# Block 0's context keys and values: two full-precision passes of 96 rows, or five split passes of 128 rows

## The chip, the cores and the metric

The kernel runs on all 8 cores of one Trainium2 chip. Each core handles 4 of the 32 sequences and nothing crosses between cores. The time is device microseconds of the slowest core, lower is better.

## What is computed

Two transformer blocks run one after the other on `x` of 32 x 100 x 256. Each has self attention, cross attention to a context of 361 tokens with 192 features, and an MLP. The part that matters here is block 0's cross attention, cut from the reference:

```python
ctx = text_embed @ W_ctx + b_ctx        # (361 x 192) @ (192 x 256)
q = _heads(h2 @ W_q)
k = _heads(ctx @ W_k)                   # 16 heads of 16
v = _heads(ctx @ W_v)
out = _attend(q, k, v)
x = x + (out @ W_out + b_out)
```

Nothing stands between `W_ctx` and `W_k` or `W_v`, so the kernel multiplies the weights with each other first. These folded weights, 192 x 256 each, are then applied to the context. All data is float32.

## The kernel before

One program is written out per engine: PE (TensorE) multiplies, ACT (ScalarE) takes exponentials and many evictions, DVE (VectorE) takes maxima and other evictions, POOL (GpSimd) rotates keys and queries, spreads the softmax sums and subtracts, SP issues the loads.

The frame of the order is 160 attention **groups**, block 0 before block 1 with some overlap. A self group is four heads of one sequence, a cross group one head. At every even n, PE runs the scores of groups n and n+1, the transposes of n-2 and n-1, then all dense steps that `TIMETABLE` puts into slots n and n+1, then the value products of n-4 and n-3. ACT, DVE and POOL go through the same slots in the same order. `TIMETABLE` is a table of numbers, and so are `LOADS` (order of the first loads on SP's queue) and `ACT_COPIES` (which transposed probabilities ACT copies; DVE copies the rest). A `!` in the table puts the later engines' part of a step into the same slot, not the next. All steps are `kind/block/sequence/part`, sequences `a` and `b` are pairs (0,1) and (2,3).

Kinds that the text speaks of:
- `mod0a`, `mod0b`, `mod1`: the modulation vectors, many products with 4 columns. `foldb`: the same with one column, for the folded biases.
- `foldk`, `foldv`: the folded weights, 4 products of 256 columns each, and one ACT eviction.
- `st`, `nm`, `t`: layer-norm statistics, normalised tokens, their transposes. `q`, `k`, `v`, `q2`: projections.
- `ck/0/s/i`: context keys of sequence s, chunk i of 128 features; `cv/0/s/0` and `cv/0/s/1`: context values of token chunks 0, 1 (128 tokens) and 2 (105 tokens).
- `ws`: block 1's context weights split into a rounded high part (ACT) and the rest (POOL). `ct`: block 1's context, transposed and split.
- `hot`: one product of constants with 256 columns; its result is never read.
- `r1`, `n1`, `o1`, `bias`: softmax sums spread over the features, features scaled, output projection, its bias; `r2`, `n2`, `o2` the same for cross attention.

In block 0, `ck` and `cv` contract over 192 features in CC = 2 chunks of KC = 96 rows, in float32:

```python
return accumulate(ps[:, 0:M], [(w0["ck"][:, c, i * P:(i + 1) * P], ctxT[:, s % 2, c]) for c in range(CC)])
```

Block 1 does the same contraction with operands split into a high and a low part of the rounded type `F32R`: `split_products` gives five products of 128 rows, namely high x high, high x low and low x high over the first 128 features, and two over the other 64 features, with high and low stacked in 128 rows. Block 1 keeps its split context in `ctx_split`; block 0 does not use that buffer.

## Time and profile before

| what | value |
|---|---|
| median of 3 runs | 461.09 us (459.89 to 515.68) |
| profiled execution, its own time | 462.56 us |
| span of its slowest core (core 3) | 460.5 us |
| spans of the 8 cores | 454.7 to 460.5 us |
| PE / ACT / DVE / POOL busy on core 3 | 94% / 62% / 62% / 43% |

The span runs from the first to the last instruction of the core, and 2.1 us of the profiled execution lie outside it. The profile page and the answers below are of core 3. A float32 product leaves two matmul records, an `F32R` product leaves one. "PEclk" is the granted clock of TensorE as a share of 2.4 GHz, so 0.50 is the lower level of 1.2 GHz.

### The profile page before, as it was taken

Reading aid. Unit: us, or ns where it says so; the run is one execution under the profiler, and the core shown is the slowest. Engines: PE = TensorE matmul, PEld = TensorE weight load, DVE = VectorE, ACT = ScalarE, POOL = GpSimd, SP = SyncE. Lnnn points to the kernel's source line nnn. Section 1 sums busy time; section 2 is a strip of 40 time slices with the busy share of each in tenths; the row PEclk is TensorE's granted clock in tenths of the full one; section 3 lists DMA queues with packets and bytes.
Section 4 is the critical chain, followed back from the end, with each engine's and each line's share of the span. In section 5 each row is a group of like instructions: output and inputs, shape, how many; then the busy total and the mean of one; then the engine's idle time right before and its main releaser. Section 6 shows DMA issues by size and latency. Waiting matters only on the chain.

```text
span 460.5 us, 10317 instructions; the slowest of 8 cores (454.7 to 460.5 us)
## 1 busy us (share of the span) xinstructions
PE 431.0 (94%) x3544; PEld 344.3 (75%) x3544; DVE 283.8 (62%) x733; ACT 286.7 (62%) x938; POOL 196.3 (43%) x234
## 2 busy tenths in 40 slices
PE   3998899999999896998998999999989999999997
PEld 3886687677678774777786878688778887887786
DVE  2344625667652573586887367578789885858731
ACT  1167855577675644845677465686594679678632
POOL 3102013063520288241866529756528845554210
PEclk9989968899999999999999999999999999999999
DMA  7970000952200000301000050000010000000000
GB/s 196 318 248 11 2 2 22 338 191 59 72 22 0 2 1 0 125 3 34 1 2 1 1 191 27 8 2 2 1 33 1 3 1 1 1 1 1 19 2 19
DMA packets 11062, 22.65 MB, mean 49 GB/s; under 512 B 4016, under 2 KB 7328, under 8 KB 9604
## 3 DMA queue, kind: packets, MB, share of 16 engines
q1 hardware_dynamic: 10448, 21.58, 15.2%
q8 instruction: 30, 0.49, 0.4%
q10 hardware_dynamic: 564, 0.41, 0.3%
q14 instruction: 20, 0.16, 0.1%
HBM read 21.58 MB, written 0.41 MB: 48 GB/s over the span
## 4 chain that ended last, share of the span: by engine, by line
PE 71%; DVE 10%; ACT 8%; issue 4%; POOL 4%; DMA 2%; ACTq 0%; POOLq 0%; DVEq 0%
PE dense L1235 42%; PE score L1431 10%; PE turned L1445 9%; PE features_out L1494 8%; ACT arena L986 5%; DVE arena L1032 2%; POOL arena L775 2%; POOL arena L774 2%; DMA arena<-in_x 2%; DVE arena L1105 1%; PE dense L1306 1%; PE dense L1363 1%; DVE arena L1058 1%; DVE arena L1140 1%; DVE arena L1171 1%
## 5 line engine op out<-in xcount | busy, mean ns | idle before, releaser
L1235 PE MATMUL dense<-arena 128*128 128x200 f32 (+9 forms) x928 | 199.7, 366 | 11.5 <-DMA arena<-in_wada 7.9
L1235 PEld LDWEIGHTS dense<-arena 128*128 128x128 f32 (+4 forms) x928 | 152.8, 191 | 37.6 <-issue 14.6
L986 ACT ACTIVATE arena<-score,arena 100x361 f32<-100x361 f32 (+1 forms) x256 | 113.2, 463 | 46.6 <-DVE arena L1032 46.0
L1032 DVE TENSOR_REDUCE arena<-score 100x1 f32<-100x361 f32 (+1 forms) x160 | 78.9, 534 | 44.7 <-PE score L1431 44.1
L774 POOL TENSOR_TENSOR arena<-arena 128x361 f32<-128x361 f32 (+1 forms) x56 | 60.7, 1084 | 65.1 <-DVE arena L1107 62.6
L1445 PE MATMUL turned<-arena 100*128 100x100 f32 (+2 forms) x512 | 63.4, 262 | 0.0
L1445 PEld LDWEIGHTS turned<-arena 100*128 100x128 f32 (+2 forms) x512 | 49.3, 147 | 18.0 <-issue 16.5
L775 POOL TENSOR_TENSOR arena<-arena 128x361 f32<-128x361 f32 (+1 forms) x56 | 59.8, 1069 | 4.4
L986 ACT ACTIVATION_READ_ACCUMULATOR arena<-score,arena 100x1 f32 x256 | 54.7, 213 | 0.0
L996 ACT COPY arena<-turned 128x300 f32<-128x300 f32 (+1 forms) x77 | 33.0, 428 | 33.4 <-PE turned L1445 33.3
L1494 PE MATMUL features_out<-arena 128*64 128x100 f32 (+5 forms) x1024 | 51.9, 255 | 0.0
L1431 PE MATMUL score<-kc,q_split 64*100 64x362 f32 x384 | 47.7, 353 | 3.4 <-ACT arena L986 2.8
L762 POOL TENSOR_TENSOR arena<-arena 100x1 f32<-100x1 f32 (+1 forms) x28 | 17.6, 629 | 77.3 <-DVE arena L1063 76.6
L1494 PEld LDWEIGHTS features_out<-arena 128*64 128x64 f32 (+5 forms) x1024 | 41.8, 124 | 11.2 <-issue 7.4
L1105 DVE TENSOR_TENSOR arena<-arena 128x361 f32<-128x361 f32 (+1 forms) x56 | 36.4, 649 | 14.6 <-ACT arena L834 13.7
L790 POOL COPY arena<-arena 100x512 f32<-100x512 f32 (+1 forms) x24 | 13.9, 580 | 71.6 <-DVE arena L1053 41.1
L834 ACT ACTIVATE arena<-dense 128x361 f32<-128x361 f32 (+1 forms) x56 | 27.3, 495 | 21.6 <-DVE kc L1184 11.9
L1431 PEld LDWEIGHTS score<-kc,q_split 64*100 64x100 f32 x384 | 26.8, 162 | 18.1 <-ACT arena L986 9.1
L1171 DVE TENSOR_TENSOR arena<-dense,arena 100x256 f32<-100x256 f32 x40 | 16.8, 421 | 35.5 <-PE dense L1235 35.3
L1040 DVE COPY arena<-turned 128x300 f32<-128x300 f32 (+1 forms) x83 | 37.5, 476 | 0.4 <-PE turned L1445 0.2
L1235 PE MATMUL dense<-ctx_split,ck_split 128*128 128x362 f32 x160 | 33.4, 345 | 0.9 <-DVE ctx_split L1155 0.4
L1235 PE MATMUL dense<-cv_split,ctx_split 128*128 128x512 f32 (+1 forms) x120 | 33.1, 409 | 0.0
(73 smaller groups left out, 434.6 us busy)
## 6 DMA issues: line engine op xcount, KB each, us to landing
arena<-in_w_f SPq DMA_DIRECT2D x4, 1024.0 KB, 11.0
arena<-in_ctxT SPq DMA_DIRECT2D x4, 270.8 KB, 9.6
arena<-in_wmod SPq DMA_DIRECT2D x1, 1024.0 KB, 10.8
arena<-in_wada SPq DMA_DIRECT2D x1, 1024.0 KB, 9.8
arena<-in_w_q SPq DMA_DIRECT2D x1, 1024.0 KB, 9.3
arena<-in_w_k SPq DMA_DIRECT2D x1, 1024.0 KB, 11.6
arena<-in_w_v SPq DMA_DIRECT2D x1, 1024.0 KB, 14.6
arena<-in_w_o SPq DMA_DIRECT2D x1, 1024.0 KB, 15.9
```

The costliest lines, as they stand in the source:

```text
L774: then_wait(nc.gpsimd.tensor_tensor(runs, runs, repeat(cos[:, 0:n], shape), ALU.mult))
L775: nc.gpsimd.tensor_tensor(dst, dst, swapped[:, ri % ROPE_SLOTS, 0:reps * n], ALU.add).then_inc(pool_done, 1)
L834: return nc.scalar.activation(dst, dense_bank(step)[:, 0:reps * n], ACT.Copy, scale=SCALE[1] if kind in ("q", "q2") else 1.0)
L986: ins = nc.scalar.activation(prob[:, n % PROBS, k * keys:(k + 1) * keys], score[0:N, n % SCORE_BANKS, k * keys:(k + 1) * keys], ACT.Exp, b ...
L996: nc.scalar.copy(probT[0:p, n % TURNED_PROBS, 0:width], turned[0:p, n % TRANSPOSE_BANKS, 0:width])\
L1032: nc.vector.tensor_reduce(negmax[:, n % PROBS, 0:heads], score[0:N, n % SCORE_BANKS, 0:heads * keys].rearrange("p (h k) -> p h k", h=heads ...
L1040: nc.vector.tensor_copy(probT[0:p, n % TURNED_PROBS, 0:width], turned[0:p, n % TRANSPOSE_BANKS, 0:width])\
L1105: then_wait(nc.vector.tensor_tensor(sw.rearrange("p (r n) -> p r n", n=n), dst.rearrange("p (r n) -> p r n", n=n), repeat(sin[:, 0:n], [P, ...
L1235: mm = nc.tensor.matmul(out_, stationary, moving, start=(n == 0), stop=(n == len(pairs) - 1))
L1431: mm = nc.tensor.matmul(acc, query, key, start=start, stop=stop)
L1445: mm = nc.tensor.transpose(turned[0:mn, n % TRANSPOSE_BANKS, t * N:(t + 1) * N], prob[:, n % PROBS, m0:m0 + mn], ident[0:N, 0:N])
L1494: mm = nc.tensor.matmul(acc, vals, probs, start=start, stop=stop)
```

## The change

1. `foldk` and `foldv` are laid out as 128 + 64 features (the 64 twice, by a second load of 64 columns of `wctxT`). ACT evicts the rounded high part, DVE writes the low part in two subtractions.
2. A new step `cs` splits block 0's context into `ctx_split`: ACT casts 128 x 722 elements to the high part, POOL subtracts for the low part. `ctx_split` is one buffer, so `cs` of sequence s waits on ACT for PE's last `ck`/`cv` of sequence s-1.
3. `ck` and `cv` of block 0 become five `F32R` products each, 362 and 256 columns wide.
4. Each block 0 context is loaded by 4 DMAs instead of 1; the load of sequence s >= 2 waits for POOL's `cs` of s-2 instead of PE's last use.
5. `TIMETABLE`, `LOADS` and `ACT_COPIES` have new numbers. The hot products go from 4 to 8 (before in slots -1, 59, 77, 77; now in -1 twice, 29, 41, 62, 66, 76, 77).

```diff
-ENGINES = {... "foldk": "LA", "foldv": "LA", "foldb": "LD",
+ENGINES = {... "foldk": "LAD", "foldv": "LAD", "foldb": "LD", "cs": "AP",
...
-    wada cols factor_ctx ident factor_v factor_k w0_co w0_qk wmod sin w0_v ctx0_0 w0_cq w0_o wada_rest w0_f1
-    w0_f2 rows cos ctx0_1
+    factor_k cols wada sin ident factor_ctx factor_v w0_cq cos w0_qk w0_v ctx0_0 wmod wada_rest ctx0_1 w0_f2
+    rows w0_co w0_f1 w0_o
...
+                    for dst, src in context0_parts(s):
+                        load(dst, src, f"ctx0_{s}")
...
+                    elif kind == "cs":
+                        pool.wait_ge(act_done, ACTS[step])
+                        nc.gpsimd.tensor_tensor(ctx_split[:, 1, :, 0:M], ctxT[:, s % 2], ctx_split[:, 0, :, 0:M], ALU.subtract)\
+                          .then_inc(pool_done, 1)
...
+                    if kind == "cs":
+                        _, L, s, i = step
+                        act.wait_ge(loaded[f"ctx0_{s}"], 16 * 4)
+                        if s:
+                            act.wait_ge(dense_ready, max(LIN["cv", 0, s - 1, 1], LIN["ck", 0, s - 1, CW[0] - 1]))
+                        return nc.scalar.copy(ctx_split[:, 0, :, 0:M], ctxT[:, s % 2])
...
-                        return nc.scalar.copy(dst, ps[0:KC, 0:CC * D].rearrange("p (c n) -> p c n", c=CC))
+                        return nc.scalar.copy(split[:, 0:CC + 1:CC], ps[:, 0:CC * D].rearrange("p (c n) -> p c n", c=CC))
...
+                        nc.vector.tensor_tensor(split[:, 1], ps[:, 0:D], split[:, 0], ALU.subtract)
+                        return nc.vector.tensor_tensor(split[REST:P, CC], ps[REST:P, D:2 * D], split[REST:P, CC], ALU.subtract)
...
-                        return accumulate(ps[:, 0:M], [(w0["ck"][:, c, i * P:(i + 1) * P], ctxT[:, s % 2, c]) for c in range(CC)])
+                        return accumulate(ps[:, 0:MR], split_products(split_columns(foldk_split, slice(i * P, (i + 1) * P)),
+                                                                      split_context(slice(0, MR))))
...
-                            mm = accumulate(ps[0:mn, k * D:(k + 1) * D],
-                                            [(ctxT[:, s % 2, c, m0:m0 + mn], w0["cv"][:, c]) for c in range(CC)])
+                            mm = accumulate(ps[0:mn, k * D:(k + 1) * D], split_products(split_context(slice(m0, m0 + mn)),
+                                                                                        split_columns(foldv_split, slice(0, D))))
```

What the new tables do at the start of PE's program. Before (the first product group is `mod0a`, 128x256 a hot product, 128x1 `foldb`, 96x256 a fold, 128x200 `q` and `k`):

```order
L1235 MATMUL dense<-arena 128x4 x8
L1265 MATMUL dense<-arena 128x256
L1306 MATMUL dense<-arena 128x100 x4
L1235 MATMUL dense<-arena 128x1 x8
L1235 MATMUL dense<-arena 96x256 x4
L1235 MATMUL dense<-arena 128x200 x8
L1235 MATMUL dense<-arena 100x256 x2
L1431 MATMUL score<-arena 100x100 x8
L1306 MATMUL dense<-arena 128x100 x4
L1235 MATMUL dense<-arena 96x256 x4
L1235 MATMUL dense<-arena 128x4 x16
```

The same place of the changed kernel:

```order
L1289 MATMUL dense<-arena 128x256
L1259 MATMUL dense<-arena 128x4 x8
L1331 MATMUL dense<-arena 128x100 x4
L1289 MATMUL dense<-arena 128x256
L1259 MATMUL dense<-arena 128x256 x8
L1259 MATMUL dense<-arena 128x200 x8
L1259 MATMUL dense<-arena 128x1 x8
L1458 MATMUL score<-arena 100x100 x8
L1259 MATMUL dense<-arena 100x256 x2
L1259 MATMUL dense<-arena 128x4 x16
```

Both folds (128x256 x8) now stand ahead of `q` and `k`, `foldb` behind them, one hot product ahead of everything and one behind the first transposes.

Around `mod0b` (128x4 x16) in slots 12 to 15, PE before (100x256 is `v` or half of `o1`; 128x361 is `ck`):

```order
L1235 MATMUL dense<-arena 100x256 x2
L1235 MATMUL dense<-arena 128x4 x16
L1235 MATMUL dense<-arena 100x256 x2
L1306 MATMUL dense<-arena 128x100 x4
L1235 MATMUL dense<-arena 128x361 x2
L1363 MATMUL dense<-arena 128x100 x2
L1235 MATMUL dense<-arena 128x200 x4
```

And now:

```order
L1259 MATMUL dense<-foldv_split,ctx_split 128x256 x10
L1259 MATMUL dense<-arena 100x256 x2
L1259 MATMUL dense<-arena 128x4 x16
L1259 MATMUL dense<-arena 100x256 x2
L1259 MATMUL dense<-foldv_split,ctx_split 105x256 x5
L1259 MATMUL dense<-arena 100x256 x2
L1331 MATMUL dense<-arena 128x100 x4
L1521 MATMUL features_out<-arena 32x100 x8
L1458 MATMUL score<-arena 100x100 x8
L1472 MATMUL turned<-arena 100x100 x8
L1259 MATMUL dense<-arena 128x200 x4
L1259 MATMUL dense<-ctx_split,foldk_split 128x362 x5
```

All value products of sequence 0 now lie around `mod0b`, and sequence 1's first `ck` (last row) follows `q2` instead of standing in slot 6. On ACT the second context split (CAST) stands there between the value evictions (105x8x16) and `v`'s (100x8x16):

```order
L958 COPY arena<-dense 128x8x16 x3
L941 COPY arena<-dense 100x8x16 [waits part_ready,dense_ready]
L941 COPY arena<-dense 100x8x16
L958 COPY arena<-dense 105x8x16 [waits dense_ready]
L958 COPY arena<-dense 105x8x16
L868 CAST ctx_split<-arena 128x2x361 [waits dense_ready,ctx0_1_loaded]
L941 COPY arena<-dense 100x8x16 [waits part_ready,dense_ready]
```

The cast is new in ACT's queue, and the evictions of `v` and of the next transposes stand behind it.

## Rows read from the trace of the kernel before

**Rows 1.** The page: busy time by engine, and the chain by engine.
```profile
PE 431.0 (94%) x3544; PEld 344.3 (75%) x3544; DVE 283.8 (62%) x733; ACT 286.7 (62%) x938; POOL 196.3 (43%) x234
...
PE 71%; DVE 10%; ACT 8%; issue 4%; POOL 4%; DMA 2%; ACTq 0%; POOLq 0%; DVEq 0%
```

**Rows 2.** Stretches: their length, then PE, PEld, DVE, ACT, POOL busy us (x), PEclk, DMA share, GB/s.
```profile
5.00:10.00 5.00, 2.13 (x10) 2.16 (x11) 0.64 (x7) 0.00 (x0) 0.33 (x2) 1.00 1.02 291
...
30.00:35.00 5.00, 5.00 (x39) 4.80 (x39) 3.22 (x13) 2.02 (x10) 0.00 (x0) 0.66 0.46 122
...
60.00:70.00 10.00, 10.00 (x41) 8.22 (x41) 1.41 (x7) 3.85 (x16) 0.55 (x1) 0.57 0.01 2
...
80.00:90.00 10.00, 9.32 (x89) 6.81 (x88) 5.79 (x16) 5.40 (x19) 0.91 (x2) 0.83 0.98 320
...
160.00:180.00 20.00, 17.41 (x118) 12.93 (x117) 11.70 (x27) 10.08 (x34) 17.02 (x15) 1.00 0.00 1
```

**Rows 3.** Timeline of PE: start us, us, what.
```profile
53.14 1.91 PE L1235 MATMUL dense<-arena 96*128 96x256 f32 x8
54.98 0.56 PE L1494 MATMUL features_out<-arena 100*32 100x100 f32 x16
...
95.66 1.41 PE L1235 MATMUL dense<-arena 96*128 96x361 f32 x4
97.00 0.74 PE L1431 MATMUL score<-kc,q_split 64*100 64x362 f32 x6
...
224.68 1.08 PE L1235 MATMUL dense<-ctx_split,ck_split 128*128 128x362 f32 x5
225.60 1.32 PE L1235 MATMUL dense<-cv_split,ctx_split 128*128 128x512 f32 x5
226.75 0.99 PE L1235 MATMUL dense<-ctx_split,ck_split 128*128 128x362 f32 x5
```

**Rows 4.** Groups of PE by form, 24 to 110 us: busy us, mean ns, idle before.
```profile
L1235 PE MATMUL dense<-arena 128*128 128x4 f32 x64 | 7.9, 260 | 0.0
```

**Rows 5.** The hot products' group, whole span.
```profile
L1265 PE MATMUL dense<-arena 128*128 128x256 f32 x8 | 3.0, 469 | 0.0
```

**Rows 6.** Groups of ACT, POOL and DVE by form: busy us, mean ns, idle before.
```profile
L871 ACT CAST kc<-arena 128x361 fp32r<-128x361 f32 x32 | 16.0, 508 | 1.7 <-POOL arena L775 1.7
L848 ACT CAST ck_split<-arena 128x512 fp32r<-128x512 f32 x4 | 2.4, 626 | 0.0
...
L774 POOL TENSOR_TENSOR arena<-arena 128x361 f32<-128x361 f32 x32 | 32.7, 1023 | 34.7 <-DVE arena L1107 33.6
L801 POOL TENSOR_TENSOR ck_split<-arena,ck_split 128x512 fp32r<-128x512 f32 x2 | 2.6, 1277 | 0.2
...
L1171 DVE TENSOR_TENSOR arena<-dense,arena 100x256 f32<-100x256 f32 x40 | 16.8, 421 | 35.5 <-PE dense L1235 35.3
```

**Rows 7.** The start, in order of time.
```profile
7.87 3.55 PE L1235 MATMUL dense<-arena 128*128 128x4 f32 x16 [7.87 <-DMA arena<-in_wada]
...
9.88 0.43 DVE L1058 BATCH_NORM_STATS2 arena<-arena 100x6 f32<-100x256 f32 x1 [0.72 <-DMA arena<-in_x]
...
10.63 0.42 DVE L1058 BATCH_NORM_STATS2 arena<-arena 100x6 f32<-100x256 f32 x1
...
12.88 0.90 PE L1306 MATMUL dense<-arena 100*128 100x100 f32 x4 [0.40 <-DVE arena L1140]
...
17.07 0.16 DVE L1124 COPY arena<-dense 128x4 f32<-128x4 f32 x1 [4.34 <-PE dense L1235]
...
20.64 0.58 ACT L877 COPY arena<-dense 96x512 f32<-96x512 f32 x1 [5.35 <-PE dense L1235]
22.00 2.01 DVE L1203 SCALAR_TENSOR_TENSOR arena<-dense,arena 128x800 f32<-128x800 f32 x2 [2.81 <-PE dense L1235]
...
24.25 0.95 PE L1431 MATMUL score<-arena 64*100 64x100 f32 x16
```

**Rows 8.** What reads and writes `ctx_split`: min/median/max ns.
```profile
L1155 DVE TENSOR_TENSOR ctx_split<-arena,ctx_split x8: 520/534/1209, 213.7 to 388.9; 128x361 fp32r<-128x361 f32 x8
```

More of the change, by code:

```diff
@@ L90, in group_heads @@
     return [2 * c + parity for c in range(part * SELF_HEADS, (part + 1) * SELF_HEADS)]
-ENGINES = {"hot": "L", "silu": "A", "mod0a": "LD", "mod0b": "LD", "mod1": "LD", "foldk": "LA", "foldv": "LA", "foldb": "LD",
+ENGINES = {"hot": "L", "silu": "A", "mod0a": "LD", "mod0b": "LD", "mod1": "LD", "foldk": "LAD", "foldv": "LAD", "foldb": "LD", "cs": "AP",
            "st": "DP", "nm": "D", "bias": "P", "t": "LA", "v": "LA", "cv": "LA",
@@ L127 @@
 TIMETABLE = """
-  -1: silu st/0/1/0 st/0/0/0 nm/0/1/0 mod0a nm/0/0/0 hot/0/2/0 t/0/a/0 foldb st/0/3/0 st/0/2/0 nm/0/3/0 foldv
-      q/0/a/0 k/0/a/0 r1/0/0/0 v/0/0/0 nm/0/2/0
-   0: t/0/b/0 bias/0/3/0 bias/0/0/0
-   1: foldk mod1
-   2: k/0/b/0
-   4: v/0/1/0
-   5: q/0/b/0 bias/0/1/0
-   6: ck/0/1/0
-   7: bias/0/2/0 n1/0/0/0! v/0/2/0 b1/0/0/0
-   8: o1/0/0/0 st/0/0/1 ck/0/0/0!
-   9: r1/0/1/0
-  10: n1/0/1/0 nm/0/0/1 b1/0/1/0 r1/0/2/0 cv/0/0/0
-  11: bias/0/0/1
-  12: o1/0/1/0 st/0/1/1 mod0b v/0/3/0 nm/0/1/1 t/0/a/1
@@ L277 @@
- 169: f1/1/d/0
- 170: f1/1/d/1
- 171: bias/1/3/2
- 173: f2/1/3/0
- 175: f2/1/3/1
+  -1: st/0/1/0 st/0/0/0 st/0/3/0 nm/0/0/0 st/0/2/0 nm/0/1/0 hot/0/1/0 silu r1/0/0/0 mod0a t/0/a/0 hot/0/4/0 foldk!
+      bias/0/3/0 foldv! q/0/a/0 k/0/a/0 foldb nm/0/2/0 nm/0/3/0
+   0: cs/0/0/0 bias/0/0/0 v/0/0/0
+   1: mod1 t/0/b/0
+   2: bias/0/1/0 k/0/b/0
+   3: bias/0/2/0
+   4: q/0/b/0
+   5: n1/0/0/0
+   6: v/0/1/0
+   7: b1/0/0/0 ck/0/0/0
+   8: o1/0/0/0 st/0/0/1 nm/0/0/1 r1/0/1/0
+   9: r1/0/2/0 bias/0/0/1
@@ new lines @@
+  10: ck/0/0/1 n1/0/1/0!
+  11: b1/0/1/0
+  12: cv/0/0/0 o1/0/1/0 mod0b v/0/2/0 cv/0/0/1 cs/0/1/0 st/0/1/1
+  13: nm/0/1/1 v/0/3/0 t/0/a/1 qs/0/0/0
+  14: q2/0/a/0!
+  15: ck/0/1/0! cv/0/1/0 cv/0/1/1 n1/0/2/0!
+  17: r1/0/3/0 qs/0/0/1
+  19: b1/0/2/0 n1/0/3/0!
+  21: o1/0/2/0
+  22: b1/0/3/0 st/0/2/1
+  24: o1/0/3/0
+  25: st/0/3/1 qs/0/1/0 ws/1/0/0 bias/0/3/1
+  26: nm/0/2/1
+  27: nm/0/3/1
+  29: ck/0/1/1 hot/0/6/0 bias/0/1/1 ws/1/0/1! cs/0/2/0
+  30: r2/0/0/0
+  31: qs/0/1/1 t/0/b/1
+  33: q2/0/b/0
@@ new lines @@
+  34: n2/0/0/0
+  35: bias/0/2/1
+  36: b2/0/0/0
+  37: ck/0/2/0!
+  38: o2/0/0/0 st/0/0/2
+  39: ws/1/0/2
+  40: ws/1/0/3 cv/0/2/0 bias/0/0/2
+  41: hot/0/3/0 nm/0/0/2
+  43: cv/0/2/1
+  44: qs/0/2/0 ws/1/0/4
+  45: ws/1/0/5!
+  46: qs/0/2/1 r2/0/1/0 cs/0/3/0
+  47: ck/0/2/1
+  48: ws/1/0/6!
+  49: n2/0/1/0
+  50: ck/0/3/0
+  51: b2/0/1/0
+  52: o2/0/1/0 st/0/1/2
+  54: nm/0/1/2
+  55: cv/0/3/0 t/0/a/2
+  56: f1/0/a/0 bias/0/1/2 f1/0/a/1 f1/0/a/2 f1/0/a/3 f2/0/0/0 f2/0/0/1 st/1/0/0 f2/0/1/0
+  57: ws/1/0/7 f2/0/1/1 nm/1/0/0 st/1/1/0
@@ new lines @@
+  77: hot/0/0/0 nm/1/1/1 ct/1/0/0 t/1/a/1
+  78: ct/1/0/1 q2/1/a/0
+  79: q2/1/a/1 nm/0/2/2
+  81: ck/1/0/0
+  82: qs/1/0/0
+  83: bias/1/1/1 ck/1/0/1
+  85: ks/1/0/0! cv/1/0/0 ck/1/0/2
+  86: ks/1/0/1!
+  87: r2/0/3/0 ck/1/0/3
+  88: cv/1/0/1
+  89: ks/1/0/2 qs/1/0/1! cv/1/0/2
+  90: cst/1/1/0 ck/1/0/4! n2/0/3/0
+  91: q2/1/a/2! ks/1/0/3 b2/0/3/0
+  92: o2/0/3/0 ck/1/0/5 cv/1/0/3
+  93: st/0/3/2 cv/1/0/4 ks/1/0/4 bias/0/3/2
+  94: ks/1/0/5 qs/1/0/2 nm/0/3/2
+  95: ck/1/0/6! ck/1/0/7 q2/1/a/3 t/0/b/2
@@ L1122, in dense_step @@
                         return adaptive_gains(ps)
+                    if kind in ("foldk", "foldv"):
+                        dve.wait_ge(act_done, ACTS[step])
+                        split, ps = foldk_split if kind == "foldk" else foldv_split, dense_bank(step)
+                        nc.vector.tensor_tensor(split[:, 1], ps[:, 0:D], split[:, 0], ALU.subtract)
+                        return nc.vector.tensor_tensor(split[REST:P, CC], ps[REST:P, D:2 * D], split[REST:P, CC], ALU.subtract)
                     if kind == "foldb":
@@ L1252, in free_bank @@
                             return
-                        if "A" in engines_of(last) and last[:2] not in (("ck", 0), ("q2", 0)):
+                        if "A" in engines_of(last) and last[:2] not in (("ck", 0), ("q2", 0)) and last[0] not in ("foldk", "foldv"):
                             pe.wait_ge(act_done, ACTS[last])
```

268 lines of the change are left out of this document (112 added, 156 removed), and 6 rows, old and new, of the table ACT_COPIES.

## The prediction

> **What bounds the kernel now.** I read the page first: PE is busy 94% of the span and holds 71% of the chain that ended last, against 10% for DVE and 8% for ACT [rows 1]. So a microsecond of PE work taken out is worth most of a microsecond, unless something else ends late at that place. The stretches show where: from 160 to 180 us PE is busy 17.4 of 20 us while POOL is busy 17.0, the rotations of block 1's first keys and queries, and PE there only fills in [rows 2]. The stretches also show the granted clock: 1.00 nearly everywhere, but 0.66 at 30 to 35 us, 0.57 at 60 to 70 us and 0.83 at 80 to 90 us [rows 2]. The first two follow the 4-column products of `mod1` and `mod0b`. The work there runs at 1.2 GHz for part of the time, at twice the price. The sum is made against the profiled execution, 462.56 us with a span of 460.5 us. The median of the runs is 461.09 us, so I subtract the same sum from the median.
>
> **Keys (8 steps).** A `ck` step before is two float32 products, four records. At full clock it begins at 95.66 us and the scores behind it at 97.00 us: 1.34 us. Block 1's step of the new form, five products of 362 columns, takes 224.68 to 225.60 us: 0.92 us [rows 3]. Saved 0.42 us x 8 = 3.4 us.
>
> **Values (12 token chunks).** Eight records of 256 columns take 53.14 to 54.98 us, 1.84 us, so 0.23 us each [rows 3]. A sequence has 12 records: 2.76 us. The new form has 15 products of 256 columns, and no such product is in the trace. From above, one costs no more than one of 362 columns, 0.92 / 5 = 184 ns. From below, no less than a 4-column product that has to load 128 columns of weights, 7.9 us / 64 = 123 ns [rows 4]. The 512-column one takes (226.75 - 225.60) / 5 = 230 ns, so the line through 230 and 184 ns gives 151 ns at 256 columns, between the two bounds, and I take that: 15 x 0.151 = 2.27 us. Saved 0.49 us x 4 = 2.0 us, with bounds 0 and 0.91 x 4 = 3.7 us. Both together: 5.4 us less PE work, bounds 3.4 and 7.1.
>
> The Trainium skill, FP8 and Floating Point Precision, section TensorE Precision Notes, counts a true float32 product as 4 passes through the array. Its TensorE: Matmul & The Clock Gate, section Back-to-back issue gap, gives N / 2.4 + 2.5 ns for a warm product of N columns. As an estimate from that page a 256-column product of the new form costs 109 ns, and the values would save (2.76 - 1.64) x 4 = 4.5 us instead of 2.0. The trace disagrees at the wider form: 184 ns for 362 columns, where that formula has 153 [rows 3].
>
> **What of it does not reach the end.** (a) Two of sequence 3's four steps lie in slots 59 to 62, in the stretch where POOL's rotations set the pace [rows 2]. They save 0.42 + about 0.2 = 0.6 us there, for nothing. (b) Sequences 0 and 1 lie in block 0's self groups, where ACT has long queues of exponentials. There I let a quarter of 2.7 us be lost, 0.7 us. So 5.4 becomes 4.1 us.
>
> **The start.** Here the tables change more than the arithmetic. Before, PE waits 7.87 us for `wada`, has its transposes at 12.88 us, then `foldb`, `foldv`, `q`, `k`, and scores at 24.25 us [rows 7]. Now three things happen. First, `wada` stands behind `factor_k` on SP's queue, 256 KB; at the 291 GB/s that the cores' DMA moves from 5 to 10 us [rows 2] this is 0.9 us. The transposes wait for x, normalised, in any case, and `mod0a` (3.4 us) would end at 12.2 us, so this is covered. Second, DVE does the statistics of sequences 3 and 2 before the second `nm`: 10.63 - 9.88 = 0.75 us each, 1.5 us, of which the waits of before hide about 0.6. The transposes come 0.9 us later. Third, PE's order. `foldv`'s 8 records took 17.07 to 20.64 us, 3.5 us, while 8 records of 256 columns take 1.84 us later [rows 3, 7]. So PE ran there at half pace, and before it `foldb` took 3.5 us for 16 records of one column, while 4-column ones later take 123 ns, 2.0 us for 16 [rows 4, 7]. Now `foldk` comes first (3.5 us at half pace), then `foldv` (1.9), `q` and `k` (1.4 each: 20.6 to 22.0 us for the first), `foldb` at full pace (2.0). With 13.8 us for the transposes, 0.7 for them and 1.2 for the hot product at half pace (0.75 us is the average of four [rows 5]), scores come at 13.8 + 0.7 + 1.2 + 3.5 + 1.9 + 2.8 + 2.0 = 25.9 us, with both folds done. Before it was 24.25 us with a fold of 1.9 us left: 26.15 us. I call the start 0, with bounds of -2 (the hot product and `foldk` bring the fast clock earlier) and +2 us (the second fold is slow too).
>
> **Hot products.** Eight of them took 3.0 us in records, so 4 products at 0.75 us [rows 5]. In place of 3 beyond the start there are 6. Those at 62 and 66 fall into the POOL-bound stretch and cost nothing. Those at 29 and 41 cost up to 0.6 us each at full clock: +1.2 us.
>
> **The splitting.** ACT's cast of 722 columns: 508 ns at 361 and 626 at 512 make 0.78 ns a column, so 626 + 210 x 0.78 = 0.79 us, four times 3.2 us. POOL's subtraction: 1023 ns at 361 and 1277 at 512 make 1.7 ns a column, so 1.6 us, or 1.8 at 2.5 ns a column; four times 7 us. DVE's fold parts: 4 at 421 ns, 1.7 us [rows 6]. What hides them: POOL is 43% busy and idle for most of the time where `cs` stands. ACT's four casts lie in stretches where PE has the next dense steps. The closest one is `cs/0/1`: it waits on ACT for PE's value products behind `mod0b`, and behind it in ACT's queue stand the evictions of `v` and `t`, for which PE's `q2` waits. PE has `v`, `t`, value products, scores and transposes in between, four records of `v` at 0.23 us, 0.5 of `t`, 0.56 of value products [rows 3], 0.95 of scores [rows 7] and as much of transposes, 3.9 us; ACT needs 0.8 for the cast and an estimated 2.7 us, at some 0.4 us an instruction, for the evictions of `cv`, `v` and `t`: 3.5 us. `ck/0/1/0` needs POOL's 1.75 us too, but has `q2`'s 1.4 us as further cover. I take 0, and up to 1 us for each of the four if the cover is gone. DVE's fold parts end under `foldb`, since `q`'s eviction (2.0 us) would be done at about 23.6 us.
>
> **Loads.** Four context DMAs in place of one add 90 KB to each context and three more issues each on SP's queue. `w0_o` comes last, and DMA is at half load between 30 and 35 us [rows 2], so it lands near 35 us; the first `o1` stands in slot 8. `rows` lets POOL wait, and `cs/0/0` stands behind it, but its key step is in slot 7. I cost the loads at 0; without the cover, a late `rows` would stall PE's first `ck`.
>
> The Trainium skill, GPSIMD Engine Reference, section Specifications, says that GpSimd shares its way to SBUF with VectorE, in contention with VectorE's instructions of two SBUF inputs. This speaks against putting 7 us more on POOL. A row that may show it: the same kind of subtraction on DVE takes 520 ns at the least and 1209 at the most [rows 8]. By that row each `cs` could lengthen one or two DVE steps by 0.7 us; as DVE is 10% of the chain, this adds under 1 us, and I leave it in the range.
>
> **Sum:** -4.1 + 0 + 1.2 + 0 = -2.9 us, so 461.1 - 2.9 = 458.2 us (459.7 for an execution like the profiled one).
>
> **Rivals.** (1) *The clock is the gain.* At 30 to 35, 60 to 70 and 80 to 90 us, core 3 loses 0.34 x 5 + 0.43 x 10 + 0.17 x 10 = 7.7 us to the lower clock [rows 2]. The hot products and another order around `mod1` and `mod0b` could keep the clock up, and the value products now stand on both sides of `mod0b`. Half of it back gives 458.2 - 3.9 = 454.3 us, all of it 450.5. Against it: `mod0b`'s sixteen 4-column products still stand in one piece, and `foldb`'s one-column products moved closer to `mod1`. (2) *The splits become the wait* (the slower side). ACT does `cs` in order, so ACT cannot begin the next evictions until PE has finished the last `ck`/`cv` of the sequence before, and PE's next `ck` waits for ACT's 0.8 and POOL's 1.75 us. If PE's cover is missing, each of sequences 1 to 3 pays up to 2.6 us, 7.7 in all: 458.2 + 7.7 = 465.9 us. It decides against the change from 2.9 / 3 = 1.0 us a sequence. For it: ACT is the busy engine in block 0's self groups. Against it: 3.9 us of cover for 3.5 of work at the tightest place. (3) *It saves the keys alone.* At 184 ns per 256-column product the values save nothing; 5.4 becomes 3.4, of which 2.4 arrives; with 1.2 for the hot products and 1 on the start, this is 460.9 us, no change. (4) *The tables.* The rest of the order is new as well, with about 21 us of PE idle outside the first wait (460.5 - 431.0 - 7.9) to be won or lost, which I can't sum; it widens every case by 4 us either way.
>
> **How the numbers follow.** The forecast case 50%, rival 1 20%, rival 2 13%, rival 3 17%. A measurement tells about 2%, 9.2 us here, from no change. Faster by more than that means below 451.9 us: half of rival 1 and a little of the forecast's tail, 0.14. Slower by more means above 470.3 us: rival 2 with the tables against it, 0.07. The range takes in the halves of rivals 1 and 2: 450 to 466 us.
>
> **What would show it.** `ck` of block 0 at 0.92 us and `cv`'s products at about 151 ns each; PE busy 3 to 5 us less; first scores near 26 us; no waits of PE for POOL's `ctx_split` row or ACT's cast; the granted clock low after `mod1` and `mod0b` as before. I am wrong if the clock row at 60 to 70 us reads about 1.00, if PE waits for the split, or if stalls in block 1, which the change leaves alone but for the tables, move by more than 3 us.

## The result and the profile after

| | before | after |
|---|---|---|
| median of 13 runs each | 460.29 us | 461.85 us |
| ratio after / before, 95% interval | | 1.0031 [1.0019, 1.0043] |
| profiled execution, its own time | 462.56 us | 461.85 us |
| spans of the cores in it | 454.7 to 460.5 us | 454.7 to 460.1 us |

The change costs 0.3%, 1.4 us, where the forecast was a gain of 2.9 us. The time of 461.85 us lies inside the forecast range, and it is within the 2% that count as no change, but it moved the other way and the interval excludes a gain. Executions in which one die ran at a visibly lower clock throughout are left out of every ratio and mean below.

The page of the changed kernel (core 4), busy time by engine and the chain by engine, answers to [rows 1]:

```profile
PE 427.0 (93%) x3572; PEld 348.5 (76%) x3572; DVE 282.8 (61%) x730; ACT 292.1 (63%) x949; POOL 204.3 (44%) x237
...
PE 77%; ACT 9%; POOL 5%; DVE 4%; issue 3%; DMA 2%; SPq 0%; POOLq 0%; ACTq 0%; DVEq 0%
```

PE does 4.0 us less work and the span is only 0.4 us shorter. Averaged over the eight cores of the two profiled executions up to 455 us, PE is busy 5.8 us less and idle 5.8 us more (26.3 us before, 32.1 now; slow products count as busy time, so this holds changes of the clock too). That is the whole puzzle: the work is gone and the end is where it was.

The new products, by form, over the span of core 4 (busy us, mean ns of one, idle before; the first three are new, the last two answer to [rows 4, 5] but cover the whole span):

```profile
L1259 PE MATMUL dense<-ctx_split,foldk_split 128*128 128x362 f32 x40 | 9.6, 373 | 0.0
...
L1259 PE MATMUL dense<-foldv_split,ctx_split 128*128 128x256 f32 x40 | 5.6, 287 | 0.0
...
L1259 PE MATMUL dense<-foldv_split,ctx_split 128*105 128x256 f32 x20 | 4.2, 346 | 0.2 <-DVE queries L1215 0.2
...
L1259 PE MATMUL dense<-arena 128*128 128x4 f32 x80 | 12.0, 286 | 7.0 <-DMA arena<-in_wada 7.0
...
L1289 PE MATMUL dense<-arena 128*128 128x256 f32 x16 | 6.3, 492 | 1.2 <-DVE arena L1230 1.2
```

A mean of one matmul here includes the pipeline, so what a step costs is read from the distance between starts. The timeline of PE on core 2, start us, us, what, against [rows 3]:

```profile
113.83 1.08 PE L1259 MATMUL dense<-ctx_split,foldk_split 128*128 128x362 f32 x5
114.84 1.23 PE L1521 MATMUL features_out<-arena 128*32 128x100 f32 x24
...
127.75 1.42 PE L1259 MATMUL dense<-foldv_split,ctx_split 128*128 128x256 f32 x10
129.05 0.53 PE L1331 MATMUL dense<-arena 100*128 100x100 f32 x4
```

This key step takes 113.83 to 114.84, 1.01 us, against the 1.34 of [rows 3]. These ten value products take 127.75 to 129.05, 1.30 us, 130 ns each. What all of them take is added up further below.

The stretches of core 4 (length, then PE, PEld, DVE, ACT, POOL busy us, PEclk, DMA share, GB/s), against [rows 2], with one more at the end:

```profile
30.00:35.00 5.00, 5.00 (x35) 4.59 (x35) 3.21 (x13) 2.75 (x13) 0.00 (x0) 0.52 0.90 263
60.00:70.00 10.00, 10.00 (x84) 8.75 (x84) 3.49 (x12) 5.98 (x27) 2.15 (x2) 0.83 0.01 2
80.00:90.00 10.00, 8.75 (x97) 6.29 (x97) 8.22 (x22) 7.07 (x23) 2.37 (x4) 1.00 0.96 311
160.00:180.00 20.00, 17.50 (x120) 12.96 (x118) 11.90 (x28) 9.54 (x33) 17.68 (x16) 1.00 0.21 72
120.00:130.00 10.00, 8.46 (x71) 6.55 (x69) 4.87 (x12) 6.73 (x21) 5.32 (x6) 0.83 0.21 55
```

The granted clock at 60 to 90 us went up (0.57 and 0.83 before; 0.83 and 1.00 now), at 30 to 35 us it went down (0.66 before, 0.52 now), and a low one appears at 120 to 130 us, where the kernel before had 1.00. It isn't on one core alone. "Clock loss" below is the length of a stretch times (1 - PEclk), mean of the eight cores of the profiled executions, in us; "idle" is PE's:

```
            clock loss        PE idle
            before  after     before  after
24 to 56    2.54    2.31      2.04    3.65
56 to 100   3.44    0.45      1.93    3.55
100 to 160  0.00    2.78      2.20    6.65
160 to 220  0.45    2.42      5.94    5.59
220 to 455  0.00    0.20      6.22    4.69
```

So the loss behind `mod0b` nearly went, and more came back between 100 and 220 us, where the kernel before had hardly any. Of the new idle time 4.5 us lie from 100 to 160 us and 3.2 us before that; behind 160 us PE is idle 1.9 us less. One execution each is compared here. The one of the kernel before ends at 457.4 us in the mean of its cores, 0.9 us above the mean of its 66 executions below, with about 1 us more clock loss; the changed kernel's is an average one. Leads read from these traces are to be taken with that much doubt.

**Where the lead was lost.** Pair i is the scores of groups 2i and 2i+1, which PE runs together. Their start, changed kernel less kernel before, mean of eight cores: first pair -0.75 us, group 16 -3.99, group 48 -3.84, group 56 -1.67, group 64 +0.95. In the slots below 48, and below 52 as well, both tables hold the same steps of PE but for the second hot product of the start and those in 29 and 41, so the leads at groups 48 and 52 can be compared: 3.8 us arrive at group 48, and 1.4 are left at group 52. From there on the tables put dense work into other slots, and the pairs of the two kernels compare only roughly. From the start of pair 24 to that of pair 26 the kernel before takes 5.61 us on every core, with PE idle for 0.21; the changed kernel takes 8.02 in the mean, with 2.02 idle and 0.85 of clock loss. Three places show the loss on core 2. PE of the changed kernel:

```profile
116.67 0.75 PE L1472 MATMUL turned<-arena 100*128 100x100 f32 x6
119.12 0.39 PE L1390 MATMUL dense<-arena 100*128 100x100 f32 x2 [1.71 <-POOL arena L798]
...
145.03 0.75 PE L1472 MATMUL turned<-arena 100*128 100x100 f32 x6
148.28 0.53 PE L1331 MATMUL dense<-arena 100*128 100x100 f32 x4 [2.51 <-DVE arena L1166]
148.65 1.07 PE L1259 MATMUL dense<-ctx_split,foldk_split 128*128 128x362 f32 x5
149.65 2.21 PE L1521 MATMUL features_out<-arena 128*32 128x100 f32 x24
151.80 1.23 PE L1458 MATMUL score<-kc,q_split 64*100 64x362 f32 x6
```

and of the kernel before:

```profile
148.07 0.62 PE L1265 MATMUL dense<-arena 128*128 128x256 f32 x2
148.53 1.03 PE L1235 MATMUL dense<-arena 96*105 96x256 f32 x4
150.74 0.53 PE L1306 MATMUL dense<-arena 100*128 100x100 f32 x4 [1.19 <-DVE arena L1140]
151.20 1.23 PE L1494 MATMUL features_out<-arena 128*32 128x100 f32 x24
152.36 0.74 PE L1431 MATMUL score<-kc,q_split 64*100 64x362 f32 x6
```

The wait at 119.12 us is `n2/0/1`'s for the spread sums of `r2/0/1` (POOL, L798). The transposes of block 1's first tokens (`t/1/a/0`) wait for DVE's normalised tokens in both. Before, a hot product and part of `cv/0/3` stood ahead of them in slot 59; now nothing does, and 1.19 us of waiting are 2.51, on every core. About 1 us of either wait is DVE's step itself, which runs beside a split of block 1's weights (`ws`) on POOL. DVE and POOL of the changed kernel:

```profile
144.81 0.40 DVE L1166 TENSOR_SCALAR arena<-arena 100x256 f32<-100x256 f32 x1
146.76 1.38 DVE L1166 TENSOR_SCALAR arena<-arena 100x256 f32<-100x256 f32 x1
...
146.73 1.26 POOL L809 TENSOR_TENSOR cv_split<-arena,cv_split 64x512 fp32r<-64x512 f32 x1
```

The same normalisation takes 0.40 us alone and 1.38 beside POOL's subtraction. It does so on all cores and in the kernel before too, so it is no part of the difference; no run moved that `ws` away. Behind the wait the same 24 feature products take 2.21 us instead of 1.23 and six scores 1.23 instead of 0.74: the lower clock. And POOL's rotations, which pace the stretch up to 178 us, start no earlier than before. The first one, of the kernel before, and after:

```profile
157.25 1.30 POOL L774 TENSOR_TENSOR arena<-arena 128x400 f32<-128x400 f32 x1 [6.81 <-DVE arena L1107]
```

```profile
157.18 1.31 POOL L782 TENSOR_TENSOR arena<-arena 128x400 f32<-128x400 f32 x1 [9.19 <-DVE arena L1127]
```

### The profile page after: what moved, and what is told of

Read it like the earlier page. It is cut to its first block, busy times and chain, and to the rows that moved or that the text cites. A ratio compares the mean times of both kernels' runs of the same rounds, so it can differ in the third digit from the quotient of the medians.

```text
span 460.1 us, 10409 instructions; the slowest of 8 cores (454.7 to 460.1 us)
## 1 busy us (share of the span) xinstructions
PE 427.0 (93%) x3572; PEld 348.5 (76%) x3572; DVE 282.8 (61%) x730; ACT 292.1 (63%) x949; POOL 204.3 (44%) x237
## 4 chain that ended last, share of the span: by engine, by line
PE 77%; ACT 9%; POOL 5%; DVE 4%; issue 3%; DMA 2%; SPq 0%; POOLq 0%; ACTq 0%; DVEq 0%
PE dense L1259 44%; PE score L1458 11%; PE turned L1472 9%; PE features_out L1521 8%; ACT arena L1006 7%; POOL arena L783 2%; POOL arena L782 2%; DMA arena<-in_wada 2%; DVE arena L1052 1%; PE dense L1390 1%; PE dense L1331 1%; ACT arena L913 1%; PE dense L1289 1%; DVE arena L1166 1%; PE dense L1368 0%
## 5 line engine op out<-in xcount | busy, mean ns | idle before, releaser
L1259 PE MATMUL dense<-arena 128*128 128x200 f32 (+6 forms) x848 | 175.7, 359 | 8.9 <-DMA arena<-in_wada 7.0
L1259 PEld LDWEIGHTS dense<-arena 128*128 128x128 f32 (+1 forms) x848 | 138.9, 191 | 29.8 <-issue 14.6
L1016 ACT COPY arena<-turned 128x300 f32<-128x300 f32 (+1 forms) x84 | 36.1, 431 | 35.5 <-PE turned L1472 35.1
L798 POOL COPY arena<-arena 100x512 f32<-100x512 f32 (+1 forms) x24 | 15.7, 652 | 70.8 <-DVE arena L1073 55.5
L1125 DVE TENSOR_TENSOR arena<-arena 128x361 f32<-128x361 f32 (+1 forms) x56 | 37.1, 663 | 15.0 <-ACT arena L847 14.7
L1060 DVE COPY arena<-turned 128x300 f32<-128x300 f32 (+1 forms) x76 | 34.3, 476 | 0.0
```

Of the source, the lines that this page charges most:

```text
L1016: nc.scalar.copy(probT[0:p, n % TURNED_PROBS, 0:width], turned[0:p, n % TRANSPOSE_BANKS, 0:width])\
L1060: nc.vector.tensor_copy(probT[0:p, n % TURNED_PROBS, 0:width], turned[0:p, n % TRANSPOSE_BANKS, 0:width])\
L1125: then_wait(nc.vector.tensor_tensor(sw.rearrange("p (r n) -> p r n", n=n), dst.rearrange("p (r n) -> p r n", n=n), repeat(sin[:, 0:n], [P, ...
L1259: mm = nc.tensor.matmul(out_, stationary, moving, start=(n == 0), stop=(n == len(pairs) - 1))
```

## Experiments

Each ratio is to the kernel before, run beside it on the same chip. The other columns are made from the n executions of each kernel, in us, since each lists the span and the mean granted clock of its cores; the 66 of the kernel before are from the three chips of the experiments, where the mean of its cores is 456.4, 456.5 and 456.6 us. "Clock loss" is span times (1 - clock); "low" is the share of core spans with a clock of 0.981 or less.

```
                             n   ratio to before [95%]      slowest  mean of     clock   mean less  low
                                                            core     8 cores     loss    clock loss
before                       66                             458.58   456.48      5.43    451.0       5%
after                        10  1.0031 [1.0019, 1.0043]    459.80   457.05      7.72    449.3      48%
e1_f32_new_tables             8  1.0062 [1.0037, 1.0088]    461.50   458.75      7.63    451.1      53%
e2_split_old_tables           6  1.0288 [1.0251, 1.0325]    471.87   468.68     13.90    454.8      96%
e3_no_extra_hots              6  1.0012 [0.9978, 1.0046]    459.38   456.55      8.55    448.0      73%
e5_double_split               8  1.0080 [1.0052, 1.0109]    462.46   459.19      9.85    449.3      69%
e6_hybrid                     9  1.0009 [0.9985, 1.0032]    459.29   455.81      4.99    450.8      19%
e7_hybrid_no_hots            11  1.0034 [1.0018, 1.0050]    459.84   456.93      6.80    450.1      40%
e8_fill                      12  1.0043 [1.0014, 1.0072]    460.41   456.94      9.21    447.7      73%
e9_..._mended                 6  1.0212 [1.0184, 1.0240]    468.17   465.37     11.58    453.8      90%
e10_spread_first              6  1.0066 [1.0045, 1.0087]    462.07   458.97      9.20    449.8      63%
e11_spread_first_fill        11  1.0023 [1.0003, 1.0043]    459.82   455.93      6.31    449.6      36%
```

"Mean less clock loss" isn't the time at a full clock, as a slow stretch can lie under a wait. But within the kernels with the new tables, whole or in part, a core that lost 1 us more to the clock ended 0.8 to 1.0 us later, so it is a fair guide. The standard error of the mean of 8 cores is 0.05 us for before, 0.1 to 0.4 for the others, so differences of half a microsecond between two variants aren't clear of noise.

**1. The tables without the arithmetic.** The kernel before, float32 products kept, with the new `LOADS`, `TIMETABLE` (less `cs`) and `ACT_COPIES`:

```diff
-  12: o1/0/1/0 st/0/1/1 mod0b v/0/3/0 nm/0/1/1 t/0/a/1
+  12: cv/0/0/0 o1/0/1/0 mod0b v/0/2/0 cv/0/0/1 st/0/1/1
...
-  59: hot/0/1/0 cv/0/3/1 t/1/a/0
+  59: nm/1/1/0 t/1/a/0 ck/0/3/1
```

> The new tables with the old arithmetic: four f32 records per key step, no context split, old loads of the context. Measured so far: the change is 1.003 of before. Theory A (the saved products were filler): the new tables cost little by themselves, and where PE waits in the changed kernel the longer f32 products fill the wait; ratio to before 1.000 to 1.006 (460 to 463 us), with PE idle about 26 us and not 32. Theory B (the tables are worse by themselves and the arithmetic is worth its 5 us): ratio 1.012 to 1.016 (466 to 468 us).

Measured 1.0062 [1.0037, 1.0088], at the upper edge of theory A's range and far from B's. In the mean of the cores, the tables, their four added hot products included, cost 458.75 - 456.48 = 2.3 us, and the clock loss rose by 2.2 of them. The arithmetic in these tables is then worth 457.05 - 458.75 = -1.7 us, all of it in work and waits, as the clock loss hardly differs (7.63 and 7.72). PE is idle for 28.1 us up to 455 us, against 26.3 before and 32.1 in the changed kernel: the split products take 4.0 us of busy time away from this kernel, and the waits around them grow by as much. At group 48 this kernel led the one before by 0.6 us and the changed one by 3.8, so 3.2 us of the arithmetic get that far and 1.7 to the end. They are lost at once: from pair 24 to pair 26 this kernel takes 6.56 us, with 1.06 idle and no clock loss on any core, and the changed one 8.02, so its lead over this kernel is 1.7 us at group 52 already. By group 24 this kernel even led the one before by 2.3 us, so what the tables cost lies behind. PE on core 2 has the wait for the spread here as well, so it belongs to the tables:

```profile
119.76 0.75 PE L1447 MATMUL turned<-arena 100*128 100x100 f32 x6
121.57 0.39 PE L1365 MATMUL dense<-arena 100*128 100x100 f32 x2 [1.06 <-POOL arena L792]
```

**2. The arithmetic with the old tables.** All of the changed kernel, with the tables of before and `cs` placed as these allow:

```diff
-   6: ck/0/1/0
+   6: ck/0/0/0
...
-  13: ck/0/0/1! n1/0/2/0 q2/0/a/0!
-  14: cv/0/0/1 cv/0/1/0 qs/0/0/0
+  13: n1/0/2/0 q2/0/a/0!
+  14: cv/0/0/1 cs/0/1/0! qs/0/0/0
+  16: ck/0/1/0!
...
+  18: cv/0/1/0
...
-  48: ck/0/3/0!
-  50: n2/0/1/0 ws/1/0/6
+  46: cs/0/3/0!
+  50: ck/0/3/0! n2/0/1/0 ws/1/0/6
```

> The five split products of 128 rows with the tables of before. Moved is only what the one split buffer forces: sequence 0's second key step from slot 13 to 8 and its first to 6, sequence 1's first keys from 6 to 16 and first values from 14 to 18, sequence 3's first keys from 48 to 50; the splits stand in slots 0, 14, 30 and 46. Theory A: most of the 5 to 6 us of PE work turns into waits here too; ratio 0.996 to 1.001. Theory B: the saving arrives, ratio 0.988 to 0.992 (455 to 457 us).

Measured 1.0288, the worst of all and outside both theories' ranges, since a third thing decided. POOL of core 2 and then PE:

```profile
76.15 1.58 POOL L813 TENSOR_TENSOR ctx_split<-arena,ctx_split 128x722 fp32r<-128x722 f32 x1 [15.84 <-ACT ctx_split L868]
77.81 1.79 POOL L820 TENSOR_TENSOR q_split<-queries,arena 128x400 fp32r<-128x400 f32 x2
```

```profile
79.69 1.22 PE L1458 MATMUL score<-kc,q_split 64*100 64x362 f32 x6 [6.14 <-issue]
80.85 1.57 PE L1472 MATMUL turned<-arena 100*100 100x100 f32 x8
82.12 1.86 PE L1259 MATMUL dense<-ctx_split,foldk_split 128*128 128x362 f32 x5
```

POOL stood 15.84 us at the head of its queue for ACT's cast of sequence 1, and the split of the queries (L820), for which PE's first cross scores wait, stood behind it. The releaser reads "issue", but PE starts at 79.69, right where L820 ends (77.81 + 1.79). Then the clock is low. This is the forecast's rival 2, dear where the split is placed badly. So the run doesn't tell what the arithmetic is worth in the old tables.

**3. Without the added hot products.** The changed kernel less those in slots 29, 41, 62 and 66:

```diff
-  29: ck/0/1/1 hot/0/6/0 bias/0/1/1 ws/1/0/1! cs/0/2/0
+  29: ck/0/1/1 bias/0/1/1 ws/1/0/1! cs/0/2/0
...
```

> The changed kernel without the hot products in slots 29, 41, 62 and 66, 0.5 to 0.6 us of PE each. If they are plain cost: 1.2 us faster than the changed kernel (ratio to before 1.000 to 1.001), since those at 62 and 66 lie in a wait. If they fill waits: no difference, 1.003. If they hold the clock: 1 to 4 us slower (1.005 to 1.012), with more stretches of granted clock below 1.00 between 90 and 180 us.

Measured 1.0012 [0.9978, 1.0046]. The profiled execution was 1.2 us earlier than the changed kernel's from group 80 on; the mean of the cores over all executions fell 0.5 us, made of 1.3 us less work and waiting and 0.8 us more clock loss. That fits a plain cost, and the case that they hold the clock (1 to 4 us slower without them) is out. But the fall of 0.5 us has a standard error of 0.3, so neither the cost nor its two parts are clear of noise.

**4. The splits doubled.** Each `cs` gets a second ACT copy and a second POOL subtraction of 600 columns whose result is not used:

```diff
+                        then_wait(nc.gpsimd.tensor_tensor(twice[:, 1], ctxT[:, s % 2, :, 0:300], ctxT[:, s % 2, :, 61:361], ALU.subtract))
...
+                        nc.scalar.copy(twice[:, 0], ctxT[:, s % 2, :, 0:300])
```

> The changed kernel with a second ACT copy (600 columns) and a second POOL subtraction (600 columns) ahead of each of the four context splits, their results unused: some 0.7 us more on ACT and 1.3 us more on POOL, each four times. If the splits are hidden: within 0.5 us of the changed kernel, 1.002 to 1.005 of before. If they are the wait that ate the gain: 3 to 8 us slower than the changed kernel, 1.010 to 1.020.

Measured 1.0080, 2.1 us over the changed kernel in the mean of the cores, between the two expected cases (under 0.5 us, and 3 to 8), and all of it is clock loss (7.72 to 9.85). PE of core 2:

```profile
122.54 1.85 PE L1262 MATMUL dense<-ctx_split,foldk_split 128*128 128x362 f32 x5 [1.30 <-ACT cv_split L863]
124.32 1.95 PE L1524 MATMUL features_out<-arena 128*32 128x100 f32 x24
```

The start at 122.54 is where POOL's split ends (it starts at 120.85 and takes 1.58: 122.43), so the releaser printed isn't the cause. In the changed kernel the same split ended at 119.15 + 1.59 = 120.74 and PE began at 120.84, with no wait counted before it: hidden with nothing to spare. One exposed wait of 1.3 us here is followed by slow products, 1.85 us where 1.07 is usual and 1.95 where 1.23 is.

**5. The new tables before slot 48, the old ones behind.** `ck/0/3/0` goes from slot 48 to 50, behind its split in 46:

```diff
-  48: ck/0/3/0!
-  50: n2/0/1/0 ws/1/0/6
+  50: ck/0/3/0 n2/0/1/0 ws/1/0/6
```

> Split products throughout; the new tables for slots below 48, the old ones from 48 on (the same steps lie on either side of slot 48 in both tables; only three hot products are renamed, and sequence 3's first key step goes from 48 to 50). In the traces the changed kernel's scores are 3.8 us ahead at group 48 and level at the end. If the second half of the new tables loses the lead: ratio to before 0.990 to 0.994 (456 to 458 us). If the lead is lost whatever the table, because the chain around block 0's MLP and POOL's rotations set the time there: ratio 0.999 to 1.003.

Measured 1.0009 [0.9985, 1.0032], the ratio of the second case. Its mechanism, the rotations, did not show: in the profiled execution the lead of 3.9 us at group 48 became 2.0 at group 52, was 2.6 at group 56, and stayed near 2.4 to the end, but over nine executions the mean of the cores is only 0.7 us below before. The cores of that execution:

```profile
core 0: 453.4 us, clock 0.996
core 1: 453.9 us, clock 0.995
core 2: 456.1 us, clock 0.989
core 3: 453.4 us, clock 0.996
core 4: 452.9 us, clock 0.996
core 5: 455.6 us, clock 0.985
core 6: 456.3 us, clock 0.989
core 7: 458.3 us, clock 0.985
```

The program is the same on each. Cores at 0.996 end at 453 us, and the time is core 7's. Over all executions 20 of 72 core spans are below 454 us, against 4 of 528 of the kernel before. But 6 of the 9 executions have a core at 0.981 or less, against 21 of 66 before (10 of 10 in the changed kernel), and that core sets the time.

**6. The same without the hot products of slots 29 and 41.**

```diff
-  41: hot/0/3/0 nm/0/0/2
+  41: nm/0/0/2
```

> The hybrid without the hot products in slots 29 and 41. By the run without the extra hot products (1.2 us earlier at the last scores) these are plain cost, 0.5 us each: 1.0 us faster than the hybrid. If they hold the clock: slower than the hybrid by 1 us or more, with granted clock below 1.00 in 90 to 120 us.

Measured 1.0034 [1.0018, 1.0050]; the mean of the cores is 1.1 us above the hybrid's, with a standard error of 0.4. Up to group 48 it led by 0.3 us more, then the low clock took 2.05 us at 120 to 140 us (0.45 in the hybrid) and 1.80 at 160 to 180 us (0.42). Over all executions the clock loss is 6.80 against 4.99. So here the hot products seem to earn more than they cost, by the clock at 120 to 140 us, behind the stretch that was expected (90 to 120). The run without them in the changed kernel points the other way. The ranges of the ratios overlap in both pairs.

**7. Work ahead of the transposes.** The changed kernel without its four added hot products, and

```diff
-  59: nm/1/1/0 t/1/a/0 ck/0/3/1
+  59: nm/1/1/0 ck/0/3/1 cv/0/3/1 t/1/a/0
...
```

> The changed kernel without the four extra hot products, and with sequence 3's second key step and last value step ahead of block 1's first transposes in slot 59, where PE waits 2.5 us for the normalised tokens and the clock falls behind it. If that wait is where the saving went: 1 us less for the filled wait, up to 2 us less for the clock and 1.2 us for the hot products, ratio to before 0.993 to 0.997. If POOL's rotations take it back: as the kernel without the hot products, 1.000 to 1.002.

Measured 1.0043 [1.0014, 1.0072], slower than either case expected. The wait at `t/1/a/0` did shrink from 2.51 to 1.07 us on core 2:

```profile
150.01 0.75 PE L1259 MATMUL dense<-foldv_split,ctx_split 128*105 128x256 f32 x5
151.83 0.36 PE L1331 MATMUL dense<-arena 100*128 100x100 f32 x2 [1.07 <-DVE arena L1166]
```

Less the clock loss this is the shortest kernel of all, 447.7 us, 3.3 below before; its clock loss is 9.21 us, 3.8 above before. Filling a wait took the wait away and not the loss.

**8. The second run with its split mended.** `cs/0/1/0` behind `qs/0/0/0` on POOL, `ck/0/3/0` in slot 51:

```diff
-  14: cv/0/0/1 cs/0/1/0! qs/0/0/0
+  14: cv/0/0/1 cs/0/1/0 qs/0/0/0
...
```

> The split products with the old tables once more. In the first such run (1.029) POOL held block 0's first cross queries behind the split of sequence 1's context, which waited 15.8 us for ACT, and PE stood 6.1 us at the scores. Here that split comes behind the queries on POOL, sequence 3's split waits its turn, and its first keys go from slot 50 to 51. If the wait on POOL was the cause: 8 us of the 12 come back, ratio 1.005 to 1.012. If the splits cost wherever they stand: it stays above 1.02.

Measured 1.0212, so it stays above 1.02, the second case. Pair 26 came back from +12.0 to +7.8 us against before. PE still waits for the split of sequence 1 (POOL has it from 77.23 to 78.82 us) and runs slowly behind it:

```profile
78.92 1.85 PE L1259 MATMUL dense<-ctx_split,foldk_split 128*128 128x362 f32 x5 [1.23 <-issue]
```

The old tables mix the steps of sequences 0 and 1, which one `ctx_split` can't serve without moves like these. How the remaining 9 us divide among them I didn't settle.

**9. The spread first.** The changed kernel with POOL's spread of sequence 1 (`r2/0/1`) ahead of the query split:

```diff
-  46: qs/0/2/1 r2/0/1/0 cs/0/3/0
+  46: r2/0/1/0 qs/0/2/1 cs/0/3/0
```

> The changed kernel with one exchange in slot 46: on POOL the spread of sequence 1's softmax sums (r2) stands ahead of the second query split (qs/0/2/1), not behind it. If POOL's order is what PE waits for there, PE's wait of 1.7 us for the spread in group 48's stretch goes on all cores, and with it the fall behind it: score pair 26 comes 1.5 to 2 us earlier than in the changed kernel; the end moves by under 1 us, since the waits at 148 us and the POOL-bound stretch at 160 to 180 us stand. If the sums themselves come late (DVE or PE), the wait stays at its 1.7 us and only its releaser changes.

Measured 1.0066, slower than the changed kernel. Pair 26 came 2.5 us later than there, not 1.5 to 2 earlier. POOL, then PE, on core 2:

```profile
121.96 0.40 POOL L798 COPY arena<-arena 100x256 f32<-100x256 f32 x1 [1.23 <-issue]
122.44 1.79 POOL L820 TENSOR_TENSOR q_split<-queries,arena 128x400 fp32r<-128x400 f32 x2
124.31 1.58 POOL L813 TENSOR_TENSOR ctx_split<-arena,ctx_split 128x722 fp32r<-128x722 f32 x1
```

```profile
122.41 0.39 PE L1390 MATMUL dense<-arena 100*128 100x100 f32 x2 [1.07 <-POOL arena L798]
...
125.99 1.12 PE L1259 MATMUL dense<-ctx_split,foldk_split 128*128 128x362 f32 x5 [1.79 <-issue]
127.04 2.21 PE L1521 MATMUL features_out<-arena 128*32 128x100 f32 x24
```

The spread now stands waiting for its sums (1.23 us), so PE's wait shrinks only from 1.71 to 1.07; and the context split ends at 125.89, so PE's `ck/0/3/0` waits 1.79 us. Slow products follow, and the clock loss at 120 to 140 us is 1.8 us on every core. In this queue, what is moved ahead exposes what is moved back.

**10. Both.** The exchange, `ck/0/3/1` and a hot product ahead of `t/1/a/0`, and `n2/0/1` back in slot 50:

```diff
-  49: n2/0/1/0
-  50: ck/0/3/0
+  50: ck/0/3/0 n2/0/1/0
...
-  59: nm/1/1/0 t/1/a/0 ck/0/3/1
+  59: nm/1/1/0 hot/0/5/0 ck/0/3/1 t/1/a/0
```

> The exchange of slot 46, and also: n2/0/1/0 back in slot 50 behind ck, and in slot 59 a hot product and ck/0/3/1 ahead of the transposes t/1/a/0, so that PE has work while DVE makes the normalised tokens; all 8 hot products stay. If order alone lost the lead, both waits of PE shrink (1.7 us at 118 us, 2.5 us at 148 us), pair 36 comes at least 3 us earlier than in the changed kernel, and the ratio to the kernel before is 0.992 to 0.997. If POOL's end at 178 us decides, or the clock takes back what the waits gave, the end moves by under 1 us: 1.001 to 1.004.

Measured 1.0023 [1.0003, 1.0043], the second case. In the profiled execution pair 36 came 1.1 us earlier than in the changed kernel, not 3; the mean of the cores over all executions is 1.1 us below it and 0.6 below before, the clock loss 6.31 us. The wait for `ctx_split` at 126 us is there as in run 9 (1.66 us). As in the hybrid, the mean gains and the slowest core (459.82 us) does not. No version beats the kernel before in the measured time.

## Why the prediction was wrong, step by step

- **Keys and values.** Nearly right in the sum, with two errors that cancel in part. On core 2, from start to start at full clock, the eight new key steps take 0.92 to 1.11 us, 8.0 us in all; the old ones take 1.24 to 1.40, about 10.3 in all, and the 1.34 of the forecast is one of the longer. So the keys save about 2.3 us and not 3.4. The value products take 126 to 130 ns in runs of ten and 147 to 155 in runs of 5 or 15, 8.3 us for all 60, against 11.0 before: 2.6 us and not 2.0. Together 4.9 against 5.4, and that the sum came so near is partly luck. The formula of the Trainium skill, TensorE: Matmul & The Clock Gate, section Back-to-back issue gap, which the page gives for an isolated product, makes 109 ns for 256 columns; the trace doesn't agree and has at least 126.
- **The start.** Called 0 with bounds of 2 us; scores at 23.5 us (mean of cores) instead of the 25.9 foreseen and 24.2 before, with `v/0/0/0` moved behind them, which the forecast's comparison left out. At the second pair, where both kernels have done it and both folds, the changed kernel leads by 1.05 us. A small gain, inside the bounds.
- **Hot products, +1.2.** Unclear: 1.3 us without the clock and 0.5 with it, by a run whose standard error is 0.3.
- **Splits at 0.** Right, with no margin at sequence 3: 0.1 us. POOL's subtraction takes 1.59 us and ACT's cast 0.82, as worked out. Runs 4 and 9 show what stands behind that edge.
- **DVE beside POOL.** The Trainium skill, GPSIMD Engine Reference, section Specifications, tells of contention of GpSimd with those VectorE instructions that have two SBUF inputs or run in a 2-port mode. The traces agree: over all cores of the changed kernel, DVE's rotation step on two SBUF operands (L1125, 128x361) averages 531 ns clear of POOL's subtractions and products and 717 ns when one runs beside it for most of its time. The context splits cost nothing by it all the same, since the DVE steps beside them on cores 2 and 4 read scores or projections from PSUM, and take their usual time (523 to 534 ns for a maximum over 361 columns, 527 in the mean). So leaving this term in the range was right.
- **Rival 1, the clock as the gain.** Its local half came: loss at 56 to 100 us fell from 3.4 to 0.5 us. The forecast's "clock low after `mod0b` as before" was wrong (0.83 at 60 to 70 us, not 0.57), and the rival did not ask whether other places might fall.
- **The first failing step** is "What of it does not reach the end". It let 1.3 of 5.4 us be lost and 4.1 arrive, and run 1 says that the arithmetic is worth 1.7 us at the end. At group 48 it was still right: by its own numbers six keys and three sequences' values less the quarter lost make 0.42 x 6 + 0.49 x 3 - 0.7 = 3.3 us, and 3.2 were there. Its list of places (block 0's self groups and the rotations) lacks the one where half of this went, slots 48 to 51: 1.5 us between pair 24 and pair 26, as 0.96 us more of waiting and 0.85 us of clock loss against the same tables with the old products, less what the one key step in between saves.
- **The second** is rival 4, "the tables", which the text said it "can't sum" and left at 0. Tables and hot products together have to carry +2.3 us in the mean of the cores (run 1), where the sum has +1.2 for the hot products and nothing more, and about +2.9 on the slowest (461.50 - 458.58). By the records nearly all is clock loss: 5.43 to 7.63 us.
- **The sum redone:** -1.7 + 2.3 = +0.6 us in the mean, as measured (457.05 - 456.48), where the forecast has -4.1 + 1.2 = -2.9. Of the 3.5 us between, 2.4 are the arithmetic that did not arrive and 1.1 the tables; with the interval of run 1, that division is good to about 1 us. The slowest core pays more: +1.2 us in its span, and half of the core spans now have a clock of 0.981 or less where it was one in twenty.

The mechanism, as far as it is shown: a PE that needs less time meets ACT, DVE and POOL where they are, and waits. PE was 94% busy and held 71% of the chain, but at the spread of sequence 1, at the transposes of block 1 and at the rotations another engine's end stood right behind PE's. The new tables make the wait at the spread (0.21 us of idle time between pairs 24 and 26 before, 1.06 with the tables alone), and the shorter products lengthen it (2.02). Runs 2, 4, 8 and 9 show single waits with slow products right behind them. That it was the idle time that lowered the clock everywhere is not shown: core 2 waited 1.71 us at 117.4 us and ran the 24 feature products at 121.84 us in 1.23 us, the tables alone had the wait of 1.06 us on every core and no loss at 120 to 140 us, run 7 has a shorter wait and more loss, and on equal programs some cores fall and others don't. What the arithmetic is worth in the old order stays open too, as both runs with it ran into waits for the split.
